# A fused recurrent-mixer, cross-attention and feed-forward decoder layer on one core: loop body reordered on four engines, softplus formed from |z|

**Profile.** How to read it: one execution, slowest core, us unless ns; L and a number is a source line. 1 busy time by engine, 2 the same in 40 slices (tenths; PEclk the granted TensorE clock), 3 DMA queues, 4 the chain that set the end, 5 groups by cost and what they waited for, 6 DMA issues and landing times.

```text
span 1562.5 us, 25940 instructions
## 1 busy us (share of the span) xinstructions
PE 1307.9 (84%) x8328; PEld 811.3 (52%) x8328; DVE 1285.9 (82%) x3056; ACT 934.0 (60%) x2009; POOL 447.1 (29%) x442
## 2 busy tenths in 40 slices
PE   5898879788897988889798888979898897978684
PEld 3345546455554645556464555546455554645552
DVE  3667888878898887988889988889889898888666
ACT  3665565657576565756656675665657566565433
POOL 2102332313223232332423233242223324232322
PEclk8999998989899898999989998999889899899587
DMA  7010101111030111103012120301111030010101
GB/s 232 9 54 21 62 1 59 51 42 67 2 106 0 40 67 40 67 0 107 0 40 67 40 67 0 107 0 44 63 40 67 0 107 0 14 68 15 41 1 54
DMA packets 65643, 72.77 MB, mean 47 GB/s; under 512 B 5840, under 2 KB 38608, under 8 KB 65604
## 3 DMA queue, kind: packets, MB, share of 16 engines
q1 hardware_dynamic: 65604, 72.28, 14.0%
HBM read 55.50 MB, written 16.78 MB: 46 GB/s over the span
## 4 chain that ended last, share of the span: by engine, by line
PE 52%; DVE 28%; issue 9%; ACT 7%; DMA 2%; SPq 1%; POOL 1%; DVEq 0%; POOLq 0%; ACTq 0%
PE bank L542 7%; PE bank L543 7%; PE bank L544 7%; DVE m_parts L1429 3%; DVE soft L1331 3%; PE bank L677 3%; DVE neg_in L1358 3%; PE bank L679 3%; PE bank L678 3%; DVE x1T_lo L1391 2%; PE bank L716 2%; PE bank L717 2%; PE bank L718 2%; DVE hid L1363 2%; DVE xT_lo L1326 2%
## 5 line engine op out<-in xcount | busy, mean ns | idle before, releaser
L542 PE MATMUL bank<-xT_hi,w_hi 128*128 128x512 f16 x768 | 307.5, 400 | 3.8 <-DVE splus L1348 2.6
L543 PE MATMUL bank<-xT_lo,w_hi 128*128 128x512 f16 x768 | 306.9, 400 | 0.0
L544 PE MATMUL bank<-xT_hi,w_lo 128*128 128x512 f16 x768 | 305.8, 398 | 0.0
L1837 POOL TENSOR_SCALAR_AFFINE_SELECT dec<-dec 128x256 f32<-128x256 f32 x256 | 114.5, 473 | 422.7 <-ACT dec L1025 422.7
L1826 POOL TENSOR_TENSOR fgate<-splus 128x512 f32<-128x512 f32 x64 | 85.8, 1341 | 369.1 <-DVE splus L1348 238.8
L1454 DVE SCALAR_TENSOR_TENSOR wts<-bank,dec 128x384 f32<-128x384 f32 x256 | 137.0, 547 | 58.6 <-PE bank L658 52.1
L1023 ACT ACTIVATE dec<-bank,a_tok 128x256 f32<-128x256 f32 x256 | 122.2, 477 | 76.1 <-PE bank L642 75.6
L965 ACT ACTIVATE soft<-soft 128x512 f32<-128x512 f32 x192 | 118.3, 623 | 80.5 <-DVE soft L1331 80.5
L1854 POOL TENSOR_TENSOR hn<-hn,normw_bc 128x1024 f32<-128x1024 f32 x31 | 73.4, 2367 | 201.4 <-DVE hn L1507 201.4
L544 PEld LDWEIGHTS bank<-xT_hi,w_lo 128*128 128x128 f16 x768 | 78.3, 102 | 101.0 <-issue 17.8
L1331 DVE TENSOR_SCALAR soft<-soft 128x512 f32<-128x512 f32 x192 | 118.4, 623 | 10.5 <-ACT soft L958 10.3
(11 more groups left out here) (172 smaller groups left out, 3140.6 us busy)
## 6 DMA issues: line engine op xcount, KB each, us to landing
x_in<-in_x_dram SPq DMA_DIRECT2D x16, 1024.0 KB, 6.6
x_res<-in_x_dram SPq DMA_DIRECT2D x16, 1024.0 KB, 7.3
ctx_v<-in_ctx_dram SPq DMA_DIRECT2D x64, 256.0 KB, 3.3
out_dram<-x2b SPq DMA_DIRECT2D x15, 1024.0 KB, 6.0
x<-in_L_attn_W_f_dram SPq DMA_DIRECT2D x1, 1024.0 KB, 5.5
x2b<-in_L_attn_W_i_dram SPq DMA_DIRECT2D x1, 1024.0 KB, 9.9
hid<-in_L_attn_W_h_dram SPq DMA_DIRECT2D x1, 1024.0 KB, 13.1
x2b<-in_L_ffn_W_dram SPq DMA_DIRECT2D x1, 1024.0 KB, 8.2
```

The costliest lines, as they stand in the source:

```text
L542: pe.matmul(to[:, :], hi, xT_hi[:, part, :], start=(part == 0), stop=False)
L543: pe.matmul(to[:, :], hi, xT_lo[:, part, :], start=False, stop=False)
L544: mm = pe.matmul(to[:, :], lo, xT_hi[:, part, :], start=False, stop=(part == CH - 1))
```

**Timings so far.**

- median of 3 runs: 1565.81 us (1564.18 to 1571.27)
- the profiled execution: time, span: 1564.58 us, 1562.5 us
- TensorE busy: 1307.9 us, 84%
- VectorE busy: 1285.9 us, 82%
- ScalarE busy: 934.0 us, 60%
- GpSimd busy: 447.1 us, 29%
- mean granted TensorE clock: 0.901

**Task.**

```python
# x, ctx: (32, 256, 512) fp32; layernorm over the last axis, no affine
def mixer(x):                       # W_f, W_i, W_h: (512, 512)
    f_pre, i_pre, h_pre = x @ W_f + b_f, x @ W_i + b_i, x @ W_h + b_h
    diff = softplus(-f_pre) - softplus(-i_pre)
    log_f, log_i = -softplus(diff), -softplus(-diff)
    log_g = where(h_pre >= 0, log(relu(h_pre) + 0.5), -softplus(-h_pre))
    a = cumsum(log_f, axis=1)
    return exp(a + cumlogsumexp(log_i + log_g - a))   # h_t = f_t h_(t-1) + (1 - f_t) g_t
def xattn(q, k):                    # k == v == ctx, 8 heads of 64; gates from 3 * 512 inputs
    ig, fg = gate_in @ igate_w.T + igate_b, gate_in @ fgate_w.T + fgate_b
    F = cumsum(log_sigmoid(fg))
    log_D = where(tril, F[s] - F[t] + ig[t], -inf); m = max(log_D)
    C = (qh @ kh.T / 8) * exp(log_D - m)
    h = C @ vh / (max(|sum C|, exp(-m)) + 1e-6)       # then layernorm of each head, * norm_w
x = layernorm(x + mixer(x))
x = layernorm(x + xattn(x, ctx))
x = layernorm(x + x @ W.T + b + x @ (up_aux @ lora_up @ lora_down @ down_aux).T)
```

**Patch.** The calls of the loop body stand in a new order on TensorE, VectorE, ScalarE and GpSimd, and `X_ORDER` deals the two turning banks to match: ("x1T", 0) now stands before ("ctxT", 3), and ("hT", 0) before ("qk", 10). On TensorE, `b_gates_ctx` stands ahead of the last two transposes of x1, and three more products stand between those transposes and `b_gates_x1`; `b_rows` and `b_max_back` stand later, with the transposes of x2 around them. On VectorE, the low parts of x2 for c = 0 and 1 are taken ahead of `b_max`, and the two scans of `a_scan(q + 1, 0)` and `a_scan(q + 1, 1)` no longer follow each other.

For the f and i gates, softplus(x) is now max(x, 0) + ln(1 + exp(-|x|)), with the bias kept outside: ScalarE takes Abs out of PSUM, then Exp with scale -1, then Ln; VectorE's one operation computes max(y, b) + ln(...), where the bank holds y = x + b. The constant part of the bias that this leaves in the difference of the two gates is added as `bias_gap` in the Exp of `a_exp_diff`. The cap stays for the h gate alone: 64 of the 192 `a_cap` operations stay, and 128 Exp of 128x512 are added on ScalarE. The order further down the lists, in the scores, the values and the feed-forward, is changed in the same way and cut here.

```diff
@@ -724,178 +725,174 @@
                 xb = x_step(q)
                 if a:
                     a_products(q + 1, 1, 0, xb)
+                    a_product(q + 1, 1, 2, 0, xb)
+                    a_product(q + 1, 1, 2, 1, xb)
                     a_product(q + 1, 1, 1, 0, xb)
+                b_turn_ctx(q, 0, xb)
+                b_turn_ctx(q, 1, xb)
+                if a:
                     a_product(q + 1, 1, 1, 1, xb)
                     a_product(q + 1, 1, 1, 2, xb)
-                b_turn_ctx(q, 0, xb)
+                b_turn_ctx(q, 2, xb)
+                b_turn_x1(q, 0, xb)
                 if a:
                     a_product(q + 1, 1, 1, 3, xb)
-                b_turn_ctx(q, 1, xb)
-                if a:
-                    a_product(q + 1, 1, 2, 0, xb)
-                b_turn_ctx(q, 2, xb)
-                if a:
-                    a_product(q + 1, 1, 2, 1, xb)
+                    a_product(q + 1, 1, 2, 2, xb)
                 b_turn_ctx(q, 3, xb)
                 if a:
-                    a_product(q + 1, 1, 2, 2, xb)
-                b_turn_x1(q, 0, xb)
-                if a:
                     a_product(q + 1, 1, 2, 3, xb)
+                b_turn_x1(q, 1, xb)
+                if a:
                     a_product(q + 1, 2, 0, 0, xb)
-                b_turn_x1(q, 1, xb)
-                if a:
                     a_product(q + 1, 2, 0, 1, xb)
                     a_product(q + 1, 2, 0, 2, xb)
                     a_product(q + 1, 2, 0, 3, xb)
+                b_gates_ctx(q, xb)
                 b_turn_x1(q, 2, xb)
                 b_turn_x1(q, 3, xb)
-                b_gates_ctx(q, xb)
-                b_gates_x1(q, xb)
                 if a:
                     a_product(q + 1, 2, 1, 0, xb)
                     a_product(q + 1, 2, 1, 1, xb)
-                b_turn_gates(q)
+                    a_product(q + 1, 2, 2, 0, xb)
+                b_gates_x1(q, xb)
                 if a:
                     a_product(q + 1, 2, 1, 2, xb)
                     a_product(q + 1, 2, 1, 3, xb)
+                b_turn_gates(q)
+                if a:
                     a_product(q + 1, 3, 0, 0, xb)
+                    a_product(q + 1, 2, 2, 1, xb)
+                    a_product(q + 1, 3, 0, 1, xb)
                 b_cumulate(q)
                 if a:
-                    a_product(q + 1, 3, 0, 1, xb)
-                    a_product(q + 1, 2, 2, 0, xb)
-                b_rows(q)
-                if a:
-                    a_product(q + 1, 2, 2, 1, xb)
+                    a_product(q + 1, 3, 0, 2, xb)
                 if f:
                     f_turn_x2(q - 1, 0, xb)
                 else:
                     prep_last(0)
-                if a:
-                    a_product(q + 1, 3, 0, 2, xb)
                 if f:
                     f_turn_x2(q - 1, 1, xb)
                 else:
                     prep_last(1)
                 if a:
+                    a_product(q + 1, 3, 0, 3, xb)
+                b_rows(q)
+                if a:
                     a_product(q + 1, 2, 2, 2, xb)
-                    a_product(q + 1, 2, 2, 3, xb)
-                b_max_back(q)
+                    a_product(q + 1, 3, 1, 0, xb)
                 if f:
                     f_turn_x2(q - 1, 2, xb)
                 else:
                     prep_last(2)
-                if a:
-                    a_product(q + 1, 3, 0, 3, xb)
                 if f:
                     f_turn_x2(q - 1, 3, xb)
                 else:
                     prep_last(3)
+                if a:
+                    a_product(q + 1, 2, 2, 3, xb)
+                b_max_back(q)
+                if a:
+                    a_product(q + 1, 3, 1, 1, xb)
+                    a_product(q + 1, 3, 1, 2, xb)
                 b_spread_max(q, 0, 0)
...
@@ -955,13 +952,21 @@
 
                 src, ready, bias = ((ps_f, f_ready, neg_bf), (ps_i, i_ready, neg_bi), (ps_h, h_ready, neg_bh))[n]
                 act.wait_ge(ready, q * CH + (c + 1))
-                nc.scalar.activation(soft[:, c % 2, n, :], src[:, :], ACT.Exp, bias=bias[:, c:c + 1],
-                                     scale=-1.0 if n == 2 else 1.0).then_inc(e_ready, 1)
+                to = soft[:, c % 2, n, :]
+                if n == 2:
+                    nc.scalar.activation(to, src[:, :], ACT.Exp, bias=bias[:, c:c + 1], scale=-1.0).then_inc(e_ready, 1)
+                else:
+                    nc.scalar.activation(to, src[:, :], ACT.Abs, bias=bias[:, c:c + 1]).then_inc(abs_ready, 1)
 
             def a_soft(q, c, n):
 
                 to = soft[:, c % 2, n, :]
-                act.wait_ge(e_capped, q * (3 * CH) + (3 * c + n + 1))
+                if n == 2:
+                    act.wait_ge(e_capped, q * CH + (c + 1))
+                else:
+                    act.wait_ge(abs_ready, q * (2 * CH) + (2 * c + n + 1))
+                    nc.scalar.activation(to, to, ACT.Exp, scale=-1.0).then_inc(eabs_ready, 1)
+                    act.wait_ge(eabs_ready, q * (2 * CH) + (2 * c + n + 1))
                 nc.scalar.activation(to, to, ACT.Ln, bias=1.0).then_inc(ln_ready, 1)
                 if n == 2:
                     act.wait_ge(ln_ready, q * (3 * CH) + (3 * c + n + 1))
@@ -970,7 +975,7 @@
             def a_exp_diff(q, c):
                 to = fgate[:, c % 2, :]
                 act.wait_ge(z_done, q * CH + (c + 1))
-                nc.scalar.activation(to, to, ACT.Exp).then_inc(ez_ready, 1)
+                nc.scalar.activation(to, to, ACT.Exp, bias=bias_gap[:, c:c + 1]).then_inc(ez_ready, 1)
 
             def a_forget(q, c, steps):
 
@@ -1099,7 +1104,7 @@
 
 
             act.preload_act_table_set("natural_log_exp_and_others")
-            act.wait_ge(bias_set, 4)
+            act.wait_ge(bias_set, 5)
             act.wait_ge(consts_set, 1)
...
@@ -1108,118 +1113,126 @@
                 steps_a = Steps(act, act_a, q * ACT_A_STEPS + ACT_A_STEPS)
                 steps_b = Steps(act, act_b, q * ACT_B_STEPS)
                 steps_f = Steps(act, act_f, q * ACT_F_STEPS - ACT_F_STEPS)
+                if a:
+                    a_exp(q + 1, 1, 0)
                 if f:
                     rstd2_of(q - 1, 0, steps_f)
-                if a:
-                    a_exp(q + 1, 1, 0)
                 b_split_hi(q, 0, xb, "ctxT")
+                b_split_hi(q, 1, xb, "ctxT")
+                if a:
+                    a_soft(q + 1, 1, 0)
+                b_split_hi(q, 2, xb, "ctxT")
+                b_split_hi(q, 0, xb, "x1T")
+                if f:
+                    b_head_rstd(q - 1, 1, steps_f)
                 if a:
                     a_exp(q + 1, 1, 1)
-                b_split_hi(q, 1, xb, "ctxT")
-                if f:
-                    b_head_rstd(q - 1, 1, steps_f)
-                b_split_hi(q, 2, xb, "ctxT")
-                if a:
-                    a_soft(q + 1, 1, 0)
                 b_split_hi(q, 3, xb, "ctxT")
-                b_split_hi(q, 0, xb, "x1T")
                 if a:
                     a_soft(q + 1, 1, 1)
-                    a_exp_diff(q + 1, 0)
+                    a_exp(q + 1, 1, 2)
                 b_split_hi(q, 1, xb, "x1T")
                 if a:
-                    a_exp(q + 1, 1, 2)
+                    a_soft(q + 1, 1, 2)
                     a_exp(q + 1, 2, 0)
                 b_split_hi(q, 2, xb, "x1T")
                 b_split_hi(q, 3, xb, "x1T")
                 if a:
-                    a_soft(q + 1, 1, 2)
                     a_soft(q + 1, 2, 0)
+                    a_exp_diff(q + 1, 0)
+                b_gates_in(q)
                 if f:
                     apply2(q - 1, 0)
-                b_gates_in(q)
+                    rstd2_of(q - 1, 1, steps_f)
                 b_exp_forget(q)
-                if f:
-                    rstd2_of(q - 1, 1, steps_f)
                 b_soft_forget(q)
...
@@ -1302,6 +1315,7 @@
                 for n, to in ((0, neg_bf), (1, neg_bi), (2, neg_bh)):
                     V.tensor_scalar(to[:, :], bias_in[:, n, :], -1.0, None, ALU.mult).then_inc(bias_set, 1)
                 V.tensor_scalar(half_bh[:, :], bias_in[:, 2, :], 0.5, None, ALU.add).then_inc(bias_set, 1)
+                V.tensor_tensor(bias_gap[:, :], bias_in[:, 1, :], bias_in[:, 0, :], ALU.subtract).then_inc(bias_set, 1)
 
                 V.tensor_tensor(gate_rows[:, D:2 * D], gate_rows[:, D:2 * D], gate_rows[:, 2 * D:3 * D], ALU.add)\
                     .then_inc(gate_sum, 1)
@@ -1325,10 +1339,10 @@
                 dve.wait_ge(xhi_ready, q * CH + (c + 1))
                 V.tensor_tensor(xT_lo[:, c, :], src[:, :], xT_hi[:, c, :], ALU.subtract).then_inc(free, 1)
 
-            def a_cap(q, c, n):
-
-                dve.wait_ge(e_ready, q * (3 * CH) + (3 * c + n + 1))
-                V.tensor_scalar(soft[:, c % 2, n, :], soft[:, c % 2, n, :], CAP, None, ALU.min).then_inc(e_capped, 1)
+            def a_cap(q, c):
+
+                dve.wait_ge(e_ready, q * CH + (c + 1))
```

(128 more changed lines are left out.)

142 lines of the change are left out of this document (62 added, 80 removed), and 9 rows, old and new, of the table X_ORDER.

**Effect.** Faster: a run takes 13.3% less time than it did.

The changed kernel took 1357.36 us (median of 4 runs, 1353.17 to 1368.41) against 1566.49 us before: a ratio of 0.8673, 95% interval 0.8615 to 0.873. It is 13.3% faster, 209 us, where 79 us had been forecast. The profile is of an execution of 1368.41 us, the longest of the four, so its span and its clock are a little worse than those of the median.

What follows compares the result with a forecast made beforehand. The prediction took TensorE and VectorE to bound the kernel together. From 1566 us it subtracted 37, 15 and 12 us of waits and 15 us of clock, giving 1487 us, range 1438 to 1560.

Steps and rivals of the forecast that it cites:

- 64 us of shorter waits of TensorE: Waits for x1T_lo, for x2T_lo and ahead of the scores: minus 37, minus 15 and minus 12 us.
- TensorE and VectorE bound the kernel together: Whole kernel: both engines busy over 80% of the span, TensorE's longest waits nearly all for VectorE.
- 128 caps less are 79 us of VectorE: VectorE loses 128 of 192 caps, 79 us at the group's mean; ScalarE gains 128 Exp, mostly having room.
- The wait for x1T_lo: TensorE's 61.6 us wait falls to about 25, with more products ahead of the gate matmuls: minus 37.
- The wait for x2T_lo falls by 15 us: TensorE's 44.7 us wait falls to 30, as two low parts leave ahead of the slow m_parts.
- The waits ahead of the scores lose a fifth: TensorE's waits of 34.8 + 22.0 us before the scores shrink with the lighter VectorE: minus 12 us.
- The clock gives back 15 us: TensorE: fewer idle stretches, each followed by 12 us at half clock, return 1 us in each of 15 bodies.
- The rival of the forecast: New half-clock stretch per body, 90 us, outweighs 64 us of shorter waits: about 1592 us; slower by over 0.5%: 0.10.

**Why the direction was right and the size was not.**

The main cause of the 13.3% is the new order, as a whole. With it and the old softplus the kernel took 1390.5 us against 1566.2, 11.3% faster. The new softplus alone, in the old order, took 1565.7 us against 1566.2 and gave nothing; on top of the new order it gives the remaining 33 us. How much the order gives alone hangs on where the 128 caps that it must then keep stand: with one of them per body beside a GpSimd addition the kernel took 1452.2 us, 7.2% faster.

The forecast of 79 us was 64 us of shorter waits of TensorE and 15 us of its clock. The profiled executions show 124.7 us less idle time of TensorE and 71.1 us less busy time for the same matmuls. Step by step:

- **TensorE and VectorE bound the kernel together, and TensorE's long waits are for VectorE.** Right as far as it went, but it left out the third engine. Before the two longest of those waits ended, VectorE itself had to wait until GpSimd was done. A VectorE operation on operands in SBUF lasted until the GpSimd operation beside it was done (3.51 us for the first write of m_parts, the negated row maximum, which took 0.29 us in the new order), while operations that read PSUM ran beside it unharmed. The Trainium skill, "SBUF — State Buffer", section "Who interferes with whom", says that the two engines share one pair of ports as an exclusive lock, and that a VectorE instruction with at most one SBUF input, outside the two-port modes, does not contend. By the same section of the Trainium skill `tensor_scalar`, the form of the caps and of the held write of m_parts, can enter such a mode, and an instruction with two SBUF inputs contends with a GpSimd instruction that reads SBUF. The traces agree, though none shows the mode itself: these `tensor_scalar` operations were held with one SBUF input, an operation of 128x2 with two SBUF inputs was held for 1.70 us, and the low parts of x1, with one input in PSUM, kept their 0.64 us.
- **128 caps less are 79 us of VectorE, about 5 us a body.** Too large, and not worth it. The caps fell by 65 us, since the mean of 623 ns held time spent waiting for GpSimd, which stayed with the caps that were kept (838 ns in the mean after). Alone, in the old order, their removal was worth nothing: the wait ahead of the gate matmuls of x1 stayed at 61.5 us, and the cap that stays there was still held for 2.56 us.
- **The wait for x1T_lo, the low part of x1, falls from 61.6 to about 25 us.** The sum was met by luck. That wait fell to 1.5 us, and a new one of 25.4 us opened for the low part of ctx, ahead of the gate matmuls that the change had moved forward. Nor is such a wait worth its length by itself: with it shortened to 15.4 us by moving two held VectorE operations behind the low parts, in the old order, 38.7 us stood in front of the next product, and the kernel was 0.8% slower.
- **The wait for x2T_lo falls by 15 us, as the cost of the first write of m_parts comes back in part ahead of the first spread of the maximum.** Mis-sized. The wait fell by all of its 44.7 us, and only 1.7 us came back at that place, as the write itself fell from 3.25 us to 0.32 us. The forecast had seen that 3.25 us was far too long and still took it as fixed.
- **The waits ahead of the scores lose a fifth, 12 us.** Mis-sized most among the waits: the idle time of all such waits fell from 66.7 to 12.5 us, while the wait ahead of the transposes of the hidden state rose from 3.1 to 19.3 us.
- **The clock gives back 15 us.** The largest miss. The same matmuls were busy for 71 us less. The forecast priced one stretch of 12 us at half clock at 6 us a body and then let only 1 us of it go. Before, such a stretch of 10 to 14 us stands in most bodies, behind an idle stretch of about 2 us; in the new order the body runs nearly all at full clock. That the clock is a cost of its own, and not only a mark of waiting, was shown by ten useless matmuls a body in that idle stretch: 160 matmuls more, 33 us less, clock 0.901 to 0.935. The Trainium skill, "TensorE: Matmul & The Clock Gate", section "HAM oscillation — how this bites in real kernels", describes a loop of thin matmuls whose waits for DMA throttle the array again each time round, and advises to restructure it so that the array stays busy. These runs agree with that advice, with waits for VectorE in place of DMA: the reordered loop has a clock of 0.955.
- **The rival of the forecast: a second half-clock stretch opens in each body.** That did not come about in the change. In the old order, with the low parts of both x1 and x2 moved ahead of the held operations, the clock fell to 0.891, and of 31 us of idle time saved 27 were lost to longer busy time.

The terms of the sum were also taken as independent, and they are not. In the old order a shortened wait came back in part as another wait, and what idle time was saved TensorE lost again at the lower clock. The lighter softplus, both of these moves and the useless matmuls, all in the old order, gave 1537.6 us, no better than the useless matmuls alone (1532.9); the order with the old softplus gave 1390.5. In that kernel TensorE was idle for 95 us less than before and busy for 79 us less; the new softplus on top took 30 us more off its idle time and nothing off its busy time. What is not settled is which of the order's many shifts are needed: the two moves above look like its core, and in the old order they are not enough. How idle time and clock bring each other about was not separated either, as no run held one fixed while the other changed.

**What to carry to other kernels.**

Where one VectorE operation takes many times what its neighbours of like shape take, look at what GpSimd runs at that moment: the end times tell it. Moving the held operation out of the way can be worth much, or nothing: in the new order one cap moved ahead of GpSimd's addition, with its Exp, was worth 62 us, and in the old order two held operations moved behind those that read PSUM made the kernel 0.8% slower. In a software pipeline with several full lists, do not sum single waits: less work or a moved operation gave nothing in the old order in four kernels (three with VectorE operations moved, one with less work), and a reordering of all lists gave 11%. And price TensorE's half-clock stretches for all bodies: here an idle stretch of 2 us was followed in most of them by 10 to 14 us at half clock.

**What the runs showed of the hardware that was not expected.**

- An operation of 128x2 elements on VectorE, 0.15 us elsewhere, took 1.70 us beside a GpSimd addition: its small size did not protect it from being held.
- After an idle stretch of about 2 us, TensorE ran at half clock (0.50) for 12 us although it was busy for 11.63 us of them in the kernel before; in the new order the same stage ran at 1.00, busy for 11.83 of 12 us.
- Ten matmuls a body without a use made the kernel 2.0% faster.
